# A convolution with linear attention: split products against plain float32 products, and a convolution that writes k and v transposed

### What does this kernel compute?

```python
qkv = jnp.einsum('bchw,oc->bohw', x, w_qkv)                       # 768 channels
dw = jax.lax.conv_general_dilated(qkv, w_dw, (1, 1), [(2, 2), (2, 2)], feature_group_count=3 * TD, ...)  # 5x5
agg = jnp.einsum('bgihw,goi->bgohw', dw.reshape(B, 96, 8, H, W), w_pw.reshape(96, 8, 8)).reshape(B, 768, H, W)
t = jnp.concatenate([qkv, agg], axis=1).reshape(B, 64, 24, H * W)
q, k, v = jax.nn.relu(t[:, :, :8]), jax.nn.relu(t[:, :, 8:16]), t[:, :, 16:]
v = jnp.concatenate([v, jnp.ones_like(v[:, :, :1])], axis=2)
vk = jnp.einsum('bhen,bhdn->bhed', v, k)
out = jnp.einsum('bhed,bhdn->bhen', vk, q)
out = (out[:, :, :-1] / (out[:, :, -1:] + EPS)).reshape(B, 512, H, W)
y = jnp.einsum('bchw,oc->bohw', out, w_proj)
scale = bn_gamma / jnp.sqrt(bn_var + BN_EPS)
return x + (y - bn_mean) * scale + bn_beta
```

### Which lines change?

No product has split operands any more: each is one plain float32 product, and the instructions that made the parts are gone, all of GpSimd's work in the three stages among them. In the first stage x is read by TensorE straight from where it was loaded, in two buffers, and the order is k, v, q, with the transposes and sums spread between the banks of the next tiles. In the second stage k and v come out of the convolution transposed, with the grid as the stationary side in 128-pixel pieces and the band as the moving side, from a copy of the grid with both column shifts; the transposes of that stage are gone, and the sum of k comes from a column of ones beside v. In the third stage q is scaled in place.

```diff
 # first stage: one bank of q, k or v
+        def x_view(par, kt, bank):
+            v = keep["x"][par][:, kt, :].rearrange("p (by yo bx xo) -> p yo xo by bx", yo=PATCH, by=NB, bx=NB)
+            return v[:, bank // 2, 2 * (bank % 2):2 * (bank % 2) + 2]
...
-                            ws = [keep[w][:, kt, col * P:(col + 1) * P] for w in ("wq_hi", "wq_lo")]
-                            xs = [v[:, kt, 2 * bank:2 * bank + 2, :] for v in (xh, xl)]
-                            for w, mv in split_passes(ws[0], ws[1], xs[0], xs[1]):
-                                last = nc.tensor.matmul(ps_qkv[n % 2][:], w, mv, start=(k == 0),
-                                                        stop=(k == PARTS * KT - 1))
+                    for kt in range(KT):
+                        last = nc.tensor.matmul(ps_qkv[n % RB][:], keep["wq"][:, kt, col * P:(col + 1) * P],
+                                                x_view(par, kt, bank), start=(kt == 0), stop=(kt == KT - 1))
...
 # first stage: the sum of v times k
-                        nc.tensor.matmul(ps_vk[half][:, 0:2 * P + 2], kh[:, slot(half, u), t], v,
-                                         start=(u == 0 and t == 0), stop=False)
-                        last = nc.tensor.matmul(ps_vk[half][:, P:2 * P + 2], kl[:, slot(half, u), t], v[:, P:],
-                                                start=False, stop=(u == UNITS - 1 and t == 1))
+                        last = nc.tensor.matmul(ps_vk[half][:, 0:P + 1], kT[r][:, t], vT[r][:, t, 0:P + 1],
+                                                start=(u == 0 and t == 0), stop=(u == UNITS - 1 and t == 1))
...
 # second stage
+        def both_shifts(s):
+            v = pair_of(s).rearrange("p b y x -> p (b y) x")[:, :, 0:NB]
+            return bass.AP(tensor=v.tensor, offset=v.offset, ap=[list(v.ap[0]), [1, 2], [GS, 2 * GS], [1, NB]])
...
-                            ws = [v[jj][:, 2 * a + b].rearrange("p o y x -> p (o y x)") for v in (bh, bl)]
-                            xs = [v[s % RING][:, :, a:a + NB, b:b + NB] for v in (gh, gl)]
-                            for w, mv in split_passes(ws[0], ws[1], xs[0], xs[1]):
-                                last = nc.tensor.matmul(ps_c[s % RING][:], w, mv, start=(k == 0), stop=(k == 11))
-                                k += 1
...
-                    for t in range(4):
-                        last = nc.tensor.transpose(ps_t[u % 2][:, t * P:(t + 1) * P],
-                                                   kvf[u % 3][:, t * P:(t + 1) * P], keep["ident"][:])
+                def conv_kv(h, s):
...
+                    for g in range(4):
+                        y0 = g // 2 * GS + g % 2 * (NB // 2)
+                        for k in range(4):
+                            a, b = k // 2, k % 2
+                            x = gs[s % RG][:, b].rearrange("p y x -> p (y x)")[:, (y0 + a) * NB:(y0 + a) * NB + P]
+                            last = nc.tensor.matmul(ps_c[s % RC][:, g * P:(g + 1) * P], x,
+                                                    band[s // NPAIR][:, k].rearrange("p o y x -> p (o y x)"),
+                                                    start=(k == 0), stop=(k == 3))
...
+                def conv_q(h, s):
...
+                    for k in range(4):
+                        a, b = k // 2, k % 2
+                        last = nc.tensor.matmul(ps_c[s % RC][:], band[2][:, k].rearrange("p o y x -> p (o y x)"),
+                                                pair_of(s)[:, :, a:a + NB, b:b + NB], start=(k == 0), stop=(k == 3))
...
+                            last = nc.tensor.matmul(ps_vk[pair % 2][:, b * (P + 2):b * (P + 2) + P + 1],
+                                                    kT[:, pair, 2 * b + t], vT[pair % 2][:, 2 * b + t, 0:P + 1],
+                                                    start=(t == 0), stop=(t == 1))
...
 # third stage: reciprocals spread, projection
-                    for i, rec in enumerate((rec_h, rec_l)):
-                        for t in range(T):
-                            at = slice(t * G32, (t + 1) * G32)
-                            one = nc.tensor.matmul(ps_r[t][:], keep["spread"][at, c % 2], rec[at, :],
-                                                   start=(i == 0), stop=(i == 1))
+                    for t in range(T):
+                        at = slice(t * G32, (t + 1) * G32)
+                        nc.tensor.matmul(ps_r[t][:], keep["spread"][at, c % 2], rec[(c // 2) % 2][at, :],
+                                         start=True, stop=True).then_inc(s_r, 1)
...
-                            for i, (w, mv) in enumerate(split_passes(ws[0], ws[1], nh[c % 2][:, t], nl[c % 2][:, t])):
-                                last = nc.tensor.matmul(ps_y[kt][:], w, mv, start=(t == 0 and i == 0),
-                                                        stop=(t == T - 1 and i == 2))
+                            last = nc.tensor.matmul(ps_y[kt][:], mt[par][:, t, kt * P:(kt + 1) * P], ring[:, c, t],
+                                                    start=(t == 0), stop=(t == T - 1))
```

More of the change, by code:

```diff
@@ L255, in phase1_qkv @@
 def phase1_qkv(nc, keep, x_d, grid_d, q_d, n_batch):
-    TILES = PARTS * KT
     NBK = NPIX // BANK
-    NT = TILES * NBK
+    NT = 2 * PARTS * NBK
     UNITS = STG // (2 * P)
-    assert (KT * UNITS) % 4 == 0 and STG - UNITS * 2 * P <= GS
+    assert UNITS % 2 == 0 and STG - UNITS * 2 * P <= GS
+    ORDER = (1, 2, 0)
+    RB = 4
     with ExitStack() as ctx:
         m = Mem(nc, ctx)
[L269 to L272, removed]
+        stage = {(j, half): m.sb(f"stage_{'qkv'[j]}{half}", [P, NPL, GS, GS]) for j in (1, 2) for half in range(KT)}
+        stage[0, 0] = stage[0, 1] = m.sb("stage_q", [P, NPL, GS, GS])
         qbuf = m.sb("qbuf", [P, NPL, PLANE])
[L274 to L280, removed]
+        kT = [m.sb(f"kt{i}", [P, 2, P]) for i in range(2)]
+        vT = [m.sb(f"vt{i}", [P, 2, P + 2]) for i in range(2)]
+        vk_m = m.sb("vk_m", [P, DIM, HT])
+        ps_qkv = [m.ps(f"ps_qkv{i}") for i in range(RB)]
+        ps_t = [m.ps(f"ps_t{i}") for i in range(2)]
         ps_vk = [m.ps(f"ps_vk{i}") for i in range(KT)]
@@ L312, in shifted, with first_bank, staged, stage_free @@
             y0, x0 = int(yo >= 2), int(xo >= 2)
-            return stage[j][:, yi * PATCH + xi:yi * PATCH + xi + 2, y0:y0 + NB, x0:x0 + NB]
+            return stage[j, half][:, yi * PATCH + xi:yi * PATCH + xi + 2, y0:y0 + NB, x0:x0 + NB]
         def planes(ap):
             return ap.rearrange("p (a b c) -> p a b c", b=NB, c=NB)
[L318 to L333, removed]
+        def first_bank(half, j):
+            return (half * PARTS + ORDER.index(j)) * NBK
+        def staged(eng, b, half, j):
+            n = first_bank(half, j) + NBK - 2
+            for odd in range(2):
+                eng.wait_ge(s_ev[odd], b * (NT // 2) + n // 2 + 3)
+        def stage_free(eng, b, half, j):
+            if j == 0:
+                eng.wait_ge(s_st[j, half], (b * KT + half) * 16 + 16)
+                eng.wait_ge(s_qst, (b * KT + half) * 16 + 16)
+            else:
+                eng.wait_ge(s_st[j, half], b * 16 + 16)
+                eng.wait_ge(s_tp, (b * KT + half) * UNITS + UNITS)
+        def units_after(pos, *parity):
+            return [u for u in range(UNITS) if 1 + u + u // 3 - u // 12 == pos and u % 2 in (parity or (0, 1))]
+        def by_batch(eng, body):
+            body(0, 0, True)
+            with eng.Fori(0, (n_batch - 2) // 2) as i:
+                body(i * 2 + 1, 1, False)
+                body(i * 2 + 2, 0, False)
+            body(n_batch - 1, 1, False)
         with nc.Block() as block:
@@ L337, in _ @@
             def _(sp):
[L338 to L351, removed]
@@ L353, in _, with stores @@
-                for j in range(PARTS):
-                    sp.sem_inc(s_st[j], 16)
-                sp.sem_inc(s_qst, 16)
[L356 to L365, removed]
+                def stores(b, grid, q):
+                    for half in range(KT):
+                        for j in ORDER:
+                            staged(sp, b, half, j)
+                            row = (j * KT + half) * P
+                            sp.dma_start(grid[row:row + P, :],
+                                         stage[j, half][:].rearrange("p a b c -> p (a b c)")).then_inc(s_st[j, half], 16)
+                        sp.dma_start(q[half * P:(half + 1) * P, :],
+                                     qbuf[:].rearrange("p a b -> p (a b)")).then_inc(s_qst, 16)
@@ new lines, in every_second @@
+                def every_second(ap, first):
+                    return ap[first:first + n_batch - 3:2]
+                for j in (1, 2):
+                    for half in range(KT):
+                        sp.sem_inc(s_st[j, half], 16)
+                sp.sem_inc(s_st[0, 0], 16)
+                sp.sem_inc(s_qst, 16)
+                load_x(nc, keep, sp, x_d, 1, 1)
+                stores(0, grid_d[0], q_d[0])
+                with sp.Fori(0, (n_batch - 2) // 2) as i:
```

(272 more changed lines are left out.)

534 lines of the change are left out of this document (186 added, 348 removed).

### What does the profiler show before the change?

One profiled execution on the slowest core, in us unless ns is written; L12 is line 12 of the kernel. 1 busy time (PEld: TensorE's weight loads), 2 busy tenths in 40 slices (PEclk: granted clock), 3 DMA queues, 4 the chain that ended last, 5 costly groups with the idle time before them and its releaser, 6 DMA issues. The chain is left out here.

```text
span 5513.5 us, 91121 instructions
## 1 busy us (share of the span) xinstructions
PE 5308.2 (96%) x27988; PEld 4246.5 (77%) x27988; DVE 3090.8 (56%) x5653; ACT 2073.4 (38%) x3718; POOL 2236.9 (41%) x1832
## 2 busy tenths in 40 slices
PE   7999999999998999999999999999999989999998
PEld 5887888888887787887887878878888766666666
DVE  5554544544545444454454544544445468888887
ACT  4445544544542222222222222222222235545454
POOL 2212212211312444444444444444444436666666
PEclk9999999999999999999999999999999999999999
DMA  5545555555543444434434344344443456776764
GB/s 227 224 201 218 224 213 213 216 226 213 212 201 138 132 124 120 133 116 129 128 114 134 121 127 128 115 131 126 122 129 118 123 197 256 267 273 259 276 259 191
DMA packets 390192, 975.19 MB, mean 177 GB/s; under 512 B 20288, under 2 KB 283296, under 8 KB 361376
## 3 DMA queue, kind: packets, MB, share of 16 engines
q1 hardware_dynamic: 318720, 905.93, 45.6%
q10 hardware_dynamic: 71424, 68.66, 3.9%
HBM read 542.94 MB, written 431.58 MB: 177 GB/s over the span
## 5 line engine op out<-in xcount | busy, mean ns | idle before, releaser
L711 POOL TENSOR_TENSOR grid_lo<-grid_in,grid_hi 128x578 fp32r<-128x578 f32 x768 | 1021.5, 1330 | 1496.7 <-DVE grid_hi L746 1496.7
L895 PE MATMUL ps_conv<-grid_hi,band_hi 128*128 128x512 f32 x3072 | 1294.0, 421 | 17.9 <-POOL grid_lo L711 17.9
L895 PE MATMUL ps_conv<-grid_lo,band_hi 128*128 128x512 f32 x3072 | 1259.2, 410 | 0.0
L895 PE MATMUL ps_conv<-grid_hi,band_lo 128*128 128x512 f32 x3072 | 1253.7, 408 | 0.0
L423 POOL TENSOR_TENSOR xl<-xraw,xh 128x1024 fp32r<-128x1024 f32 x120 | 346.7, 2948 | 1219.6 <-ACT xh L374 1219.6
L832 ACT ACTIVATE kv_agg<-ps_conv 128x512 f32<-128x512 f32 x512 | 306.7, 599 | 1315.5 <-PE ps_conv L895 1315.5
L895 PEld LDWEIGHTS ps_conv<-grid_lo,band_hi 128*128 128x128 f32 x3072 | 582.3, 190 | 171.5
L895 PEld LDWEIGHTS ps_conv<-grid_hi,band_hi 128*128 128x128 f32 x3072 | 583.2, 190 | 159.3 <-issue 18.0
L895 PEld LDWEIGHTS ps_conv<-grid_hi,band_lo 128*128 128x128 f32 x3072 | 585.7, 191 | 143.3
L531 PE MATMUL ps_qkv<-xh,wq_hi 128*128 128x512 f32 x1536 | 613.5, 399 | 81.8 <-ACT stage_v L389 61.7
L531 PE MATMUL ps_qkv<-xl,wq_hi 128*128 128x512 f32 x1536 | 603.6, 393 | 0.0
(11 more groups left out here) (122 smaller groups left out, 9300.0 us busy)
## 6 DMA issues: line engine op xcount, KB each, us to landing
grid_in<-grid SPq DMA_DIRECT2D x384, 578.0 KB, 4.0
q_raw<-relu_q SPq DMA_DIRECT2D x80, 1024.0 KB, 9.4
grid<-stage_q SPq DMA_DIRECT2D x32, 2312.0 KB, 6.9
grid<-stage_k SPq DMA_DIRECT2D x32, 2312.0 KB, 6.9
grid<-stage_v SPq DMA_DIRECT2D x32, 2312.0 KB, 7.0
xraw<-in_x SPq DMA_DIRECT2D x32, 2048.0 KB, 10.5
relu_q<-qbuf SPq DMA_DIRECT2D x32, 2048.0 KB, 11.1
relu_q<-q_agg ACTq DMA_DIRECT2D x256, 256.0 KB, 2.4
```

The lines of the kernel that those rows point to most:

```text
L711: nc.gpsimd.tensor_tensor(gl[s % RING][:].rearrange("p b y x -> p (b y x)"), xin[c % RING][:, 2 * half:2 * half + 2].rearrange("p b y x -> ...
L895: last = nc.tensor.matmul(ps_c[s % RING][:], w, mv, start=(k == 0), stop=(k == 11))
```

### How long did it take before?

| | before |
|---|---|
| time, median of 3 | 5521.25 us (5519.53 to 5521.57) |
| the profiled execution | 5515.23 us, span 5513.5 us |
| busy in the span | TensorE 96%, its weight loads 77%, DVE 56%, ScalarE 38%, GpSimd 41% |
| granted TensorE clock, mean | 0.993 |
| first stage, 20 to 1660 us | TensorE 1545.27, DVE 803.77, ScalarE 825.11, GpSimd 358.52 us busy; DMA 0.51 |
| second stage, 1700 to 4450 us | TensorE 2731.93, DVE 1345.47, ScalarE 717.75, GpSimd 1199.92 us busy; DMA 0.41 |
| third stage, 4500 to 5480 us | TensorE 939.37, DVE 862.78, ScalarE 493.77, GpSimd 647.98 us busy; DMA 0.69 |

### What happened to the run time?

New time over old: 1.3614, so slower.

The changed kernel takes 7515.58 us (median of 4, 7514.72 to 7516.36) against 5520.39 us for the kernel before in the same runs: a ratio of 1.3614 (95% interval 1.3591 to 1.3638), 1,995 us more.

What follows compares the result with a forecast made beforehand. The prediction took TensorE to bound the kernel, so that time follows the cost of the products. Its terms summed as 5521 + 225 + 260 + 180 - 15, about 6170 us, with a range of 5980 to 6420.

Steps and rivals of the forecast that it cites:

- the cost of a product in the first stage: First stage: 1536 products go from 0.68 to 0.88 us each, +305 us; +225 with some 80 of waits returned.
- the upper part of the range: Range of 5980 to 6420 us: its upper part allowed for x read in steps of four elements and loads that show.
- 210 were forecast: Start-up and first stage: +225 us for the stage, with start-up saving 15.
- the other terms of that stage: First stage: transposes stay, sums of v and k stay about as dear, dropped waits for splits return some 80 us.
- A plain float32 product costs more than a split one: All stages: 512 columns cost 0.88 us plain, against 0.68 split, or 0.74 split in the convolution.
- The second stage: Convolutions of q, k and v: +260 us in sum, with hardly a wait to win back.
- the 195 forecast: Second stage: 1024 q products go from 0.74 to an estimated 0.93 us each, +195 us.
- the 70 forecast: Second stage, k and v: 2048 products and 2048 transposes become 8192 products of 128 columns, 1,800 us: +70 us.
- Weight loads for every 128 columns: Second stage, k and v: 0.22 us per 128-column product assumed loads hidden; loads that show were left to the range's upper part.
- The third stage: Third stage: 1024 products +205 us, reciprocals about +35, less 60 of waits, +180 us in all.
- the 35 forecast: Third stage: spreading the reciprocals in plain float32 costs about +35 us.
- Work taken off the other engines: GpSimd and DVE: the work removed was off the path; returned waits were put at some 80 and 60 us.

### Why the prediction had the direction right and the size wrong

**The main cause.** Of the 1,995 us that the change costs, 1,429 come from one detail: TensorE now reads x where the load put it, in steps of four float32 elements (16 bytes), and its instructions of 512 columns then start 0.90 us apart in place of 0.43. With the elements side by side, everything else kept, the kernel took 6086.3 us in place of 7515.6; in steps of two it took 6088.3, in steps of eight 7568.3; and the kernel before, changed only to read its split x in steps of four, went from 5517.9 to 6493.8 us. The granted clock of the first stage was at its full level in all of these runs (0.99 to 1.00 by stretch, the level of 2.4 GHz), and in the changed kernel the idle time of TensorE ahead of these instructions was 15.6 us in all and the DMA queues were less busy than before (0.27 against 0.51). So the time is spent inside the instruction; as only the layout of its moving operand (the one that streams through the array) was changed between the runs, it must go into reading that operand.

The Trainium skill has this on its page "SBUF — State Buffer", section "Door 1: The DMA port swizzle", in the note on cachelines: memory is read in lines of 16 bytes, and full rate asks for at least two hits in each line. The runs agree where that rule is taken by its second half: steps of 8 bytes are free (6088 us), steps of 16 and of 32 bytes both halve the rate. The note's closing figure, that four float32 elements are a free distance, doesn't hold for a step of four. No run tells a line of 16 bytes from a plain limit on the step between 8 and 16 bytes, and only elements of 4 bytes were run.

**The step that failed.** The term that failed is the cost of a product in the first stage. The prediction let 1536 products go from 0.68 to 0.88 us, +305, less waits, +225 in all, and left the step of four for the upper part of the range, which reached 250 us above the likeliest time. Its 0.88 us was read from the products of the denominators, whose operand lies side by side, and carried over to an operand that doesn't. A product of x measured 1.80 us, two instructions of 0.90. Start-up and the first stage together measured +1,607 us where 210 were forecast, and 1536 x (1.80 - 0.88) = 1,410 us is the whole of that miss. With the step removed the first convolution began at 1904.8 us against 1727.0 before, +178, so the other terms of that stage were sound in their sum. The price of the step could not be read from any row of the kernel before: ScalarE, DVE and GpSimd did the reading of x in steps, and every moving operand of TensorE lay side by side, or in rows of 16 that do. That this was the second task of those engines, beside the split, was the thing to notice.

**A plain float32 product costs more than a split one: right.** Three instructions on the split parts (one-pass ones, 0.227 us each) cost 0.68 us for 512 columns. The plain product is two instructions of 0.436 us in the projection, 0.87 us in all, against a forecast of 0.88. The Trainium skill's page "FP8 and Floating Point Precision", section "TensorE Precision Notes", counts four passes for true float32; the trace fits that, if each of the two instructions, at 0.43 to 0.436 us against 0.227 for a one-pass one, is two passes. This is most of the rest of the loss: with the step removed the kernel still takes 6086.3 us against 5517.9, 568 us more, a ratio of 1.103.

**The second stage: +212 us where 260 were forecast.** A pair's q products take 3.44 us where 12 split instructions at 0.245 us took 2.94: 256 pairs, +128, less than the 195 forecast, since an instruction of a float32 product took 0.43 us on the shifted rows too, with no more of the extra that the instructions on the split parts paid there (0.245 us against 0.227). For k and v, making them transposed costs 3.57 us a pair; before, the starts of the groups of transposes lay 3.37 to 3.40 us apart, 3.39 in the mean, convolution and transposes together. That is +0.18 us for 512 pairs, about +90, near the 70 forecast. Weight loads for every 128 columns were feared, and hardly show (0.112 us an instruction).

**The third stage: +181 us where 180 were forecast, closer than its terms.** The projection's 1024 products cost 0.19 us more each, about 195 us in all; spreading the reciprocals takes 1.07 us a chunk in place of 0.67, 128 times, +51 us against the 35 forecast; and the idle time of TensorE in this stage fell from 70.5 to 24.1 us, so 46 us of waits came back where 60 were expected. The three make +200; what saved the other 19 us is not traced.

**Work taken off the other engines: worth the waits it had caused and no more, as forecast.** GpSimd fell from 2236.9 to 32.8 us busy and DVE from 3090.8 to 2024.5, and the kernel got slower, since TensorE was the limit in each stage before and after. The busy time of the engines before, and then of the changed kernel with the elements of x side by side:

```profile
PE 5308.2 (96%) x27988; PEld 4246.5 (77%) x27988; DVE 3090.8 (56%) x5653; ACT 2073.4 (38%) x3718; POOL 2236.9 (41%) x1832
PE 5996.3 (99%) x32532; PEld 4010.0 (66%) x32532; DVE 2024.1 (33%) x3784; ACT 1244.6 (20%) x2054; POOL 32.8 (1%) x53
```

Over their spans of 5513.5 and 6084.6 us TensorE was idle for 205 and 88 us: 117 us came back, where the forecast had put waits at 80 and 60 us and start-up at 15.

### What carries over to other kernels?

Before a staging copy is removed, ask what else it does: a copy made for another number format may also be the one that lays the operand side by side, and TensorE then pays for the layout in every instruction that reads it (here 12 times for each element of x: six column blocks, two instructions each). Check the innermost step of each moving operand in bytes: here, with elements of 4 bytes, steps of 4 and 8 bytes ran at the same rate, 16 and 32 bytes at half of it. A price read from one instruction need not carry over to another of the same shape whose operands lie another way.

### What did the runs show that was not expected?

- The cost of a step is a jump and not a slope: 0.43, 0.43, 0.90 and 0.92 us for steps of 1, 2, 4 and 8 float32 elements.
- It is the same for one pass in the high part's format (0.46 us) as for half a float32 instruction (0.90 us). Both formats have 4 bytes an element.
- Where TensorE read rows of 16 elements, in the convolution, the one-pass instructions took 8% longer than in the projection (0.245 against 0.227 us) and the two-pass ones did not (0.43 and 0.436 us). That the short rows are the reason was not tested.
